# The order of the scan's end, and the residual after attention formed by token among the experts

## What was changed

At the scan's end: four buffers for the products with C in place of three; the matmuls of the values move from between the last sums to behind the mean of squares of the first norm; `D * u` is added one sum earlier; half of the residual's centring goes ahead of the last sum. Some of ScalarE's and GpSimd's side work is planned one to four states later, `D * u` about three earlier, and the variance of z plus epsilon goes from VectorE to GpSimd.

At attention's end: GpSimd makes `woc`, which is Wo less its mean over the output channels, in the room of the down weights; the matmuls with `woc` and one addition of `x2sb` (the centred input of attention plus the centred bias) give the centred input of the experts at once. tanh(g) goes into `ctx`. The residual itself is formed by token in `YOUT`, from `x2b` and from `ctx` times Wo, between the groups of experts. The router's eight columns stand ahead of the first group's weights; its own load and tile are gone, and the variance follows the first group.

```diff
 YLAG = 4
+PBS = 4
...
         hb = sb("hb", [P, 3, 2, L])
-        w13s = sb("w13s", [P, K2, GROUPS, 2 * INTER])
+        w13s = sb("w13s", [P, K2, E + GROUPS * 2 * INTER])
         w2s = sb("w2s", [P, MM, D])
...
         sp = sb("sp", [P, 3, 2, L])
-        pb = sb("pb", [P, 3, 2, OWN])
+        pb = sb("pb", [P, PBS, 2, OWN])
         xzs = sb("xzs", [P, 2, L])
...
         ctx = sb("ctx", [P, SLOTS, P])
-        x3 = sb("x3", [P, K2, P])
+        x2sb = sb("x2sb", [P, K2, P])
+        wos = sb("wos", [P, SLOTS])
+        wom = sb("wom", [P, SLOTS])
+        negm = sb("negm", [P, 1])
+        woc = raw_dn[:, 0:SLOTS * D].rearrange("p (s d) -> p s d", s=SLOTS)
         bT = sb("bT", [P, K2, P])
...
                     loaded(g, "csb_a" if n < C_FIRST else "csb_b")
-                    if n >= 3:
-                        g.wait_ge(sem["yacc"], n - 2)
+                    if n >= PBS:
+                        g.wait_ge(sem["yacc"], n - PBS + 1)
                     c = csb[:, n, :].rearrange("p (a l) -> p a l", a=1).to_broadcast([P, 2, OWN])
-                    g.tensor_tensor(pb[:, n % 3], hb[:, n % 3, :, L - OWN:], c, ALU.mult).then_inc(sem["p"], 1)
+                    g.tensor_tensor(pb[:, n % PBS], hb[:, n % 3, :, L - OWN:], c, ALU.mult).then_inc(sem["p"], 1)
                 yield T["y"]
...
                     g.tensor_scalar(kT[:, v, :, MAIN:], khat[:, :, MAIN:], con[:, c + 1:c + 2], con[:, cb + 1:cb + 2], ALU.mult, ALU.add).then_inc(sem["kT"], 1)
+                g.wait_ge(sem["woc_sum"], 2)
+                g.wait_ge(sem["down"], 2)
+                g.tensor_tensor(woc, wo[:, :, :], wom[:, :].rearrange("p (s a) -> p s a", a=1).to_broadcast([P, SLOTS, D]), ALU.add).then_inc(sem["woc"], 1)
                 g.wait_ge(sem["x2"], 2)
...
                     g.tensor_scalar(x2b[:, k, :], x2[:, k, :], gbv[:, k:k + 1], None, ALU.add).then_inc(sem["x2b"], 1)
+                g.wait_ge(sem["negm"], 2)
+                g.wait_ge(sem["x2s"], 2)
+                for k in range(K2):
+                    g.tensor_scalar(x2sb[:, k, :], x2s[:, k, :], gbv[:, k:k + 1], negm[:, :], ALU.add, ALU.add).then_inc(sem["x2sb"], 1)
                 g.wait_ge(sem["lv"], 1)
...
                 g.wait_ge(sem["pool_const"], 1)
+                g.wait_ge(sem["zstat"], 4)
+                g.tensor_scalar(zv[:, :], zmv[:, :, 1], LN_EPS, None, ALU.add).then_inc(sem["zvar"], 1)
                 g.wait_ge(sem["zvar"], 1)
...
                     a.activation(gbv[:, k:k + 1], ps[:, VBB, k:k + 1], ACT.Identity, scale=tg[:, 1:2], bias=gbo[:, k:k + 1]).then_inc(sem["gbv"], 1)
+                a.wait_ge(sem["negm"], 1)
+                a.activation(negm[:, :], ps[:, VBB, K2:K2 + 1], ACT.Copy).then_inc(sem["negm"], 1)
                 a.wait_ge(sem["mxT"], 1)
...
-                squared(X3C, sq3, "sq3", "x3c", "bT")
+                for k in range(K2):
+                    a.wait_ge(sem["bT"], k + 1)
+                    a.activation(sq3[:, k, :], bT[:, k, :], ACT.Square).then_inc(sem["sq3"], 1)
                 a.wait_ge(sem["r_half"], 1)
-                a.wait_ge(sem["lg"], 1)
-                a.activation(rt[:, 0], ps[:, LG, 0:E], ACT.Tanh, scale=r_half[:, :]).then_inc(sem["lg_tanh"], 1)
+                a.wait_ge(sem["h13"], 1)
+                a.activation(rt[:, 0], ps[:, GB[0], 0:E], ACT.Tanh, scale=r_half[:, :]).then_inc(sem["lg_tanh"], 1)
                 for g in range(GROUPS):
...
                         a.wait_ge(sem["hg"], g - NG + 1)
-                    a.activation(mth[:, g % NG, :], ps[:, GB[g % NG], 0:INTER], ACT.Silu, scale=r3[:, :]).then_inc(sem["m_silu"], 1)
+                    a.activation(mth[:, g % NG, :], ps[:, GB[g % NG], h1_at(g):h1_at(g) + INTER], ACT.Silu, scale=r3[:, :]).then_inc(sem["m_silu"], 1)
                     for i, (c0, c1) in enumerate(BATCHES):
...
                 step_sizes(1)
-                v.wait_ge(sem["zstat"], 4)
-                v.tensor_scalar(zv[:, :], zmv[:, :, 1], LN_EPS, None, ALU.add).then_inc(sem["zvar"], 1)
                 for e in range(2):
...
                 loaded(v, "csb_b")
-                v.wait_ge(sem["yacc"], n - 2)
+                v.wait_ge(sem["yacc"], n - PBS + 1)
                 v.wait_ge(sem["h"], NS)
                 c = csb[:, n, :].rearrange("p (a l) -> p a l", a=1).to_broadcast([P, 2, OWN])
-                v.tensor_tensor(pb[:, n % 3], hb[:, n % 3, :, L - OWN:], c, ALU.mult).then_inc(sem["p_last"], 1)
+                v.tensor_tensor(pb[:, n % PBS], hb[:, n % 3, :, L - OWN:], c, ALU.mult).then_inc(sem["p_last"], 1)
                 v.wait_ge(sem["zg"], 1)
...
                 copied(X2C, x2s, "x2s", "x2c", "sq2")
+                loaded(v, "wo")
+                v.tensor_reduce(wos[:, :], wo[:, :, :], AX_X, ALU.add).then_inc(sem["woc_sum"], 1)
+                v.wait_ge(sem["woc_sum"], 1)
+                v.tensor_scalar(wom[:, :], wos[:, :], -1.0 / D, None, ALU.mult).then_inc(sem["woc_sum"], 1)
                 v.wait_ge(sem["scaled"], 2)
...
                         v.wait_ge(sem["rec_a"], s - 1)
-                    v.tensor_tensor(ctx[:, s, :], ps[:, PVB[s], 0:P], rec[:, s, :], ALU.mult).then_inc(sem["ctx"], 1)
+                    v.scalar_tensor_tensor(ctx[:, s, :], ps[:, PVB[s], 0:P], tg[:, 1:2], rec[:, s, :], ALU.mult, ALU.mult).then_inc(sem["ctx"], 1)
                 v.wait_ge(sem["zeros"], 3)
...
                     v.wait_ge(sem["wo_ps"], k + 1)
-                    v.wait_ge(sem["x2b"], k + 1)
-                    v.scalar_tensor_tensor(x3[:, k, :], ps[:, WOB[k], 0:P], tg[:, 1:2], x2b[:, k, :], ALU.mult, ALU.add).then_inc(sem["x3"], 1)
-                copied(X3C, bT, "bT", "x3c", "sq3")
+                    v.wait_ge(sem["x2sb"], k + 1)
+                    v.tensor_tensor(bT[:, k, :], ps[:, WOB[k], 0:P], x2sb[:, k, :], ALU.add).then_inc(sem["bT"], 1)
                 v.wait_ge(sem["var3"], 1)
...
                     gate = rt[:, 5, g - NSH:g - NSH + 1] if g >= NSH else r_gate[:, :]
-                    v.scalar_tensor_tensor(hg[:, g * INTER:g * INTER + INTER], ps[:, GB[g % NG], INTER:2 * INTER], gate, mth[:, g % NG, :], ALU.mult, ALU.mult).then_inc(sem["hg"], 1)
+                    v.scalar_tensor_tensor(hg[:, g * INTER:g * INTER + INTER], ps[:, GB[g % NG], h1_at(g) + INTER:h1_at(g) + 2 * INTER], gate, mth[:, g % NG, :], ALU.mult, ALU.mult).then_inc(sem["hg"], 1)
                 v.wait_ge(sem["r_gate"], 1)
...
                 pe.wait_ge(sem["duT"], 2)
+                def x_centred(c):
+                    loaded(pe, "xo")
+                    pe.matmul(ps[:, X1C[c], 0:P], cA, xT[:, c, :], start=True, stop=False)
+                    pe.matmul(ps[:, X1C[c], 0:P], cNJ, xT[:, 1 - c, :], start=False, stop=False)
                 for n in range(1, NS + YLAG):
...
                         k = n - YLAG
-                        if k == NS - YLAG:
-                            pe.wait_ge(sem["h"], NS - 2)
-                            for t in range(T2):
-                                mm = pe.matmul(ps[:, VB[0], t * D:t * D + D], kin[:, t, :], wkv[:, D:], start=True, stop=True)
-                            mm.then_inc(sem["v_ps"], 1)
-                            pe.matmul(ps[:, VB[1], 0:D], kin[:, 2, :], wkvd[:, D:], start=True, stop=True).then_inc(sem["v_ps"], 1)
+                        if k == NS - YLAG - 1:
                             pe.wait_ge(sem["ud"], 2)
...
                         if k == NS - 1:
+                            x_centred(0)
                             pe.wait_ge(sem["p_last"], 1)
...
                             pe.wait_ge(sem["p"], k + 1)
-                        pe.matmul(ps[:, YB, 0:D], ident, flat(pb[:, k % 3]), start=(k == 0), stop=(k == NS - 1)).then_inc(sem["yacc"], 1)
+                        pe.matmul(ps[:, YB, 0:D], ident, flat(pb[:, k % PBS]), start=(k == 0), stop=(k == NS - 1)).then_inc(sem["yacc"], 1)
                 yield T["y"] + 1
-                loaded(pe, "xo")
-                for c in range(K2):
-                    pe.matmul(ps[:, X1C[c], 0:P], cA, xT[:, c, :], start=True, stop=False)
-                    pe.matmul(ps[:, X1C[c], 0:P], cNJ, xT[:, 1 - c, :], start=False, stop=False)
+                pe.wait_ge(sem["h"], NS)
+                x_centred(1)
                 centred(yo, X1C, "yz", "x1c", False)
...
                 mean_square(VAR1, sq, "sq1", "var1")
+                pe.wait_ge(sem["h"], NS)
+                for t in range(T2):
+                    mm = pe.matmul(ps[:, VB[0], t * D:t * D + D], kin[:, t, :], wkv[:, D:], start=True, stop=True)
+                mm.then_inc(sem["v_ps"], 1)
+                pe.matmul(ps[:, VB[1], 0:D], kin[:, 2, :], wkvd[:, D:], start=True, stop=True).then_inc(sem["v_ps"], 1)
                 pe.wait_ge(sem["xn"], 1)
...
                     for k in range(K2):
-                        mm = pe.matmul(ps[:, WOB[k], 0:P], wo[:, s, k * P:k * P + P], ctx[:, s, :], start=(s == 0), stop=(s == SLOTS - 1))
```

(81 more changed lines are left out.)

## The computation

```python
# x (4, 256, 256), ctx (4, 256, 128)
x = x + tanh(g_xattn[0]) * scan_block(ctx, layernorm(x))
x = x + tanh(g_ffn[0]) * ffn(layernorm(x))
x = x + tanh(g_xattn[1]) * attention(layernorm(x), ctx)
x = x + tanh(g_ffn[1]) * experts(layernorm(x))

def scan_block(ctx, z):                # 256 channels, 16 states
    u = silu(conv4(ctx @ in_proj.T) + conv_b)
    dt, B, C = split(u @ x_proj.T)     # dt = softplus(dt @ dt_proj.T + b)
    state[t] = state[t - 1] * exp(dt[t] * A) + dt[t] * u[t] * B[t]
    y[t] = sum_n state[t, n] * C[t, n] + D * u[t]
    return y * silu(z)

def ffn(x):                            # weights rounded to float8 values
    return (silu(x @ gate * gs) * (x @ up * us)) @ down * ds

def attention(x, ctx):                 # 16 heads of 16; q and k normed per head
    q = ln(x @ Wq + bq)
    c = softmax(q @ ln(k_main).T / 4) @ v_main + softmax(q @ ln(k_dca).T / 4) @ v_dca
    return c @ Wo + bo

def experts(X):                        # 8 experts of 176, best 2, and 2 shared
    scores = sigmoid(X @ gate_w.T)
    g = the two best by scores + router_bias, made to sum to one
    return sum_e g[e] * (silu(X @ W1[e]) * (X @ W3[e])) @ W2[e] + shared(X)
```

## The kernel as it stood

| | before |
|---|---|
| time, median of 2 (lowest to highest) | 106.42 us (106.0 to 106.83) |
| profiled execution: time, and span of the slowest core | 106.49 us, 104.1 us |
| spans of cores 0 to 7 | 104.0, 101.9, 104.1, 103.8, 104.1, 103.9, 101.4, 102.7 us |
| granted clock of cores 0 to 7 | 0.984, 1.000, 0.984, 0.984, 0.984, 0.984, 1.000, 1.000 |

### Its profile

How to read it: one execution, slowest core, us unless ns; L and a number is a source line. 1 busy time by engine, 2 the same in 40 slices (tenths; PEclk the granted TensorE clock), 3 DMA queues, 4 the chain that set the end, 5 groups by cost and what they waited for, 6 DMA issues and landing times.

```text
span 103.9 us, 1945 instructions; the slowest of 8 cores (101.4 to 104.1 us)
## 1 busy us (share of the span) xinstructions
PE 92.9 (89%) x728; PEld 78.3 (75%) x728; DVE 57.1 (55%) x113; ACT 60.2 (58%) x145; POOL 48.2 (46%) x66
## 2 busy tenths in 40 slices
PE   5999999899999989949998799568999999999990
PEld 4778586889999768929998699356998766776870
DVE  1019579989689995688732304791373286213101
ACT  1346998999999699388554147016864143505410
POOL 7101999999988693799999300800000200000000
PEclk9999999999999999995799999999999999999999
DMA  1989922899999999830000000000000000000001
GB/s 39 242 220 306 321 92 39 176 295 312 326 329 304 350 342 354 310 144 0 0 0 0 0 6 0 0 0 0 6 6 0 0 0 0 0 0 0 0 0 50
DMA packets 3080, 11.87 MB, mean 114 GB/s; under 512 B 488, under 2 KB 1016, under 8 KB 2688
## 3 DMA queue, kind: packets, MB, share of 16 engines
q1 hardware_dynamic: 2768, 11.41, 35.0%
q10 hardware_dynamic: 304, 0.35, 1.4%
HBM read 11.62 MB, written 0.14 MB: 113 GB/s over the span
## 4 chain that ended last, share of the span: by engine, by line
PE 60%; ACT 23%; DVE 10%; issue 3%; POOL 1%; DVEq 0%
PE ps L1136 12%; ACT dA L573 9%; PE ps L995 7%; PE ps L1126 6%; PE ps L872 5%; PE ps L1076 3%; DVE hb L740 3%; DVE cv L690 3%; PE ps L1008 2%; PE ps L982 2%; ACT sp L614 2%; PE ps L1064 2%; PE ps L1083 2%; PE ps L1033 2%; PE ps L1118 1%
## 5 line engine op out<-in xcount | busy, mean ns | idle before, releaser
L740 DVE TENSOR_TENSOR_SCAN hb<-dA,ps 128x512 f32<-128x512 f32 x15 | 17.2, 1201 | 1.7 <-ACT dA L573 1.2
L573 ACT ACTIVATE dA<-dt_sb,negA 128x255 f32<-128x255 f32 x30 | 13.1, 504 | 1.2 <-DVE hb L740 1.2
L963 PEld LDWEIGHTS ps<-diag,duT 128*128 128x128 f32 x96 | 12.2, 191 | 2.1 <-issue 1.0
L963 PE MATMUL ps<-diag,duT 128*128 128x128 f32 x96 | 12.6, 277 | 0.6 <-ACT duT L577 0.5
L1136 PE MATMUL ps<-w13s,bT 128*128 128x352 f32 x40 | 12.6, 461 | 0.0
L360 POOL TENSOR_TENSOR pb<-hb,csb 128x256 f32<-128x256 f32 x15 | 10.7, 726 | 2.1 <-DVE hb L740 2.0
L1136 PEld LDWEIGHTS ps<-w13s,bT 128*128 128x128 f32 x40 | 7.4, 190 | 3.4
L982 PE MATMUL ps<-pb,cst 128*128 128x256 f32 x32 | 9.2, 383 | 0.4 <-POOL pb L360 0.4
L324 POOL TENSOR_SCALAR mags<-mags 128x512 f32<-128x512 f32 x4 | 6.0, 1490 | 7.2 <-ACT mags L606 7.2
L561 ACT ACTIVATE raw_gu<-ps,r 128x176 f32<-128x176 f32 x10 | 4.1, 407 | 8.3 <-PE ps L1136 8.3
L995 PE MATMUL ps<-xn,raw_gu 128*128 128x128 f32 x48 | 7.3, 326 | 1.3 <-DVE xn L757 1.3
(11 more groups left out here) (223 smaller groups left out, 196.7 us busy)
## 6 DMA issues: line engine op xcount, KB each, us to landing
w13s<-in_w SPq DMA_DIRECT2D x2, 1760.0 KB, 19.3
w2s<-in_w SPq DMA_DIRECT2D x1, 1792.0 KB, 26.1
raw_gu<-in_w_gu SPq DMA_DIRECT2D x3, 512.0 KB, 9.4
raw_dn<-in_w_dn SPq DMA_DIRECT2D x1, 768.0 KB, 11.4
csb<-c_rows SPq DMA_DIRECT2D x1, 704.0 KB, 7.8
wo<-in_w_o SPq DMA_DIRECT2D x1, 512.0 KB, 12.7
con<-in_cons SPq DMA_DIRECT2D x1, 406.0 KB, 10.1
csb<-c_rows SPq DMA_DIRECT2D x1, 320.0 KB, 5.6
```

What stands on the lines that cost most here:

```text
L573: a.activation(dA[:, n % 3, e, 1:L], dt_sb[:, e, 1:L], ACT.Exp, scale=negA[:, e, n:n + 1]).then_inc(sem["dA"], 1)
L740: v.tensor_tensor_scan(flat(hb[:, n % 3]), flat(dA[:, n % 3]), ps[:, input_bank(n), :], 0.0, ALU.mult, ALU.add).then_inc(sem["h"], 1)
L963: mm = pe.matmul(to, duT[:, t, e * P:e * P + P], diag[:, t, DIAG.index(n), :], start=True, stop=True)
```

## Expected

TensorE was taken as behind at the scan's end and without gaps among the experts. 106.4 - 1.5 (scan's end) - 1.4 (clock) is 103.5, without the clock 104.9; between them 103.8 us, range 102.7 to 105.2.

## Measured

The kernel now needs 1.7% less time.

| | before | changed |
|---|---|---|
| time, median (runs) | 106.76 us (10) | 104.98 us (11) |
| ratio, 95% interval | | 0.9828 [0.9769, 0.9887] |
| profiled execution, time | 106.49 us | 105.14 us |
| spans of cores 0 to 7 | see above | 101.7, 101.3, 102.7, 103.2, 101.6, 101.5, 101.5, 101.5 us |
| granted clock of cores 0 to 7 | see above | 1.0, 0.983, 1.0, 0.967, 0.983, 1.0, 1.0, 1.0 |

What follows compares the result with a forecast made beforehand.

Steps and rivals of the forecast that it cites:

- the three terms: Whole kernel: scan's end 1.5 us off, clock of gate and up 1.4 us off, experts nil.
- the forecast's own case to the other side: Whole kernel: the clock falls on one core all the same, the experts lose a few tenths; 105.0 us, within 2%.
- The scan's end: 1.5 us forecast: Scan's end: 1.15 us from the last product's earlier start, some 0.4 from the residual's half, less any hold by VectorE's roundings.
- The forecast's 0.4 us for half of the residual's centring: Scan's end: some 0.4 us saved because this half no longer follows the last sum.
- VectorE's roundings: Scan's end: roundings ahead of xn, the normed input, may hold back part of the 1.5 us; no size given.
- The clock: 1.4 us forecast at two in three: Gate and up: 1.4 us of the 1.6 counted, limited by the slowest core of full clock; two chances in three.
- if the clock stays up, 1.6 us go there: Gate and up: with the gap ahead filled and full clock on all cores, 48 instructions take 5.62 us, not 7.25.
- Attention's output and the experts: nil forecast: Attention's end and experts: a start some 2.65 us sooner is offset by 2.61 us of added TensorE work; net nil.
- 2.65 us sooner: Experts: their first matmul, before at 81.99 us, starts this much sooner without the centring and the router's turn.
- The 2.61 us of added matmuls: Experts: TensorE also carries the variance (0.44), the residual (0.44) and four products of ctx with Wo (1.73).

## Looking back

### Why the prediction came out as it did

**The main cause.** The gain rests on two parts of the change, and with either left out it was gone. The first was forecast: the values' three matmuls (1.29 us) were taken off the end of the scan and put where TensorE waited ahead of gate and up. The scan's output y then came sooner, and the 48 matmuls of gate and up took 5.62 us on all cores, where five of eight had taken 7.25 at a lowered clock. Moved alone onto the kernel before, they gave 1.1 us on every core of full clock, but a time ratio of only 0.9922 [0.9887, 0.9956], because the clock fell later instead and cost more there. With them alone put back, the changed kernel is at 0.9998 [0.9962, 1.0034] of the kernel before. The second was not forecast: the small matmuls of the bias's mean and the wait for them, between the two halves of attention's scores, place that later fall where it costs less. The changed kernel without them is at 1.0038 [0.9956, 1.0121]. These three runs are on a chip on which the changed kernel itself was not run; its own ratio, 0.9828 [0.9769, 0.9887] and 0.989 [0.9788, 0.9993] on another chip, is set beside theirs.

The time of the changed kernel, 104.98 us for a forecast of 103.8 and a range of 102.7 to 105.2, lies at the range's upper end, since two of the three terms were too large. It came out as the forecast's own case to the other side, 105.0 us, said: the clock falls all the same, and the experts lose a little. That the range holds it owes something to luck, since what made the later fall cheap stood in no term. (Two chances in three of 1.4 us would also have given 104.0 and not 103.8.)

**The scan's end: 1.5 us forecast, 0.59 measured.** The forecast read the wait of the last product with C (1.27 us, 0.13 after) rightly, as the move alone shows: it brought 1.16 us up to y. What was left out is the same diff's re-planning of GpSimd: an operation of 1.49 us, which rounds a piece of the down weights, moved from two states earlier to just ahead of the last two products that GpSimd makes. TensorE's sums then waited for those products, and y came 0.62 us later than it could. With that one operation put behind the products, the changed kernel took 0.62 us less at full clock, and its time was 103.99 us, 0.9774 [0.9702, 0.9846] of the kernel before. The forecast's 0.4 us for half of the residual's centring came out as 0.07 at most: with that operation out of the way, y came 1.48 us after the last scan, and 1.46 with the values moved alone, and gate and up came 3.90 us behind y in place of 3.97. With the residual's first half gone from there, TensorE's centring of y began 0.40 us after y's first half in place of 0.58, and by its third matmul 0.07 us of that were left. The forecast had feared that VectorE's roundings would hold the normed input of gate and up; they did not: it starts 0.03 us after ScalarE's last operation on the norm's scale, before and after the change.

**The clock: 1.4 us forecast at two in three.** The step "if the clock stays up, 1.6 us go there" was right for its stage: 5.62 us on all cores where five had 7.25, and 7.25 again on five of eight when the values' matmuls were put back. It was wrong as a term of the sum, because it took the fall of the clock for a property of that gap. On some cores the clock fell later, in attention: on the slowest core of the profiled execution it was 0.62 and 0.52 in two stretches of 4 us. From the first silu of the convolution to the output, two cores with one fall in the scores lost 0.8 and 0.9 us and the slowest core, with a longer one, 1.97 (91.71 us, less 89.74, the mean of the five of full clock), against 1.6 for the fall in gate and up. With the values moved alone, where the fall comes behind the scores, it cost 1.4 and 2.8 us; in the changed kernel without the bias's mean, at the same place, 1.4 and 2.9. Part of the difference is a wait: behind the scores TensorE waits for VectorE's maxima, 0.66 us at full clock, and scores at half clock run into that wait. The slowest core was almost always one whose clock had fallen: its granted clock read 0.983 or less in nine of ten executions of the changed kernel (0.996 in the tenth) and 0.984 in ten of eleven of the kernel before (0.997 in the other). Of the 1.8 us, 0.85 stand at full clock; the other 0.9 by subtraction is what falls cost less now. On the second chip, where the ratio gives 1.2 us, the same subtraction leaves 0.3. That split is worked out, not isolated.

The page "TensorE: Matmul & The Clock Gate" of the Trainium skill, in "What's actually happening", says that a monitor sets this clock by how busy the array has been. No run here contradicts that, but the busy time in the profile did not foretell a fall: with TensorE's waits filled, 7.98 of the 8 us up to the microsecond of the fall were busy on one core, and the clock fell on seven of eight.

**Attention's output and the experts: nil forecast, 0.13 us lost.** The first group was to start 2.65 us sooner and started 2.51 sooner: the forecast took its start before from the chain of waits (81.99 us), where the timeline has 81.85. The 2.61 us of added matmuls were 2.64. A chain shortened by what is then issued as more work on the engine that bounds the next stage brings nothing. The making of the centred Wo on GpSimd (1.89 us) and the mean of the bias cost no time at full clock: the 2.51 us are all of what attention's end was shortened by (2.95 to 0.44 us), and without the mean of the bias it was 89.71 us from the first silu to the output for 89.72.

**What the forecast did not name.** Up to the end of the last scan the changed kernel is 0.39 us ahead. Moving the variance of z to GpSimd is not the reason: with that alone the kernel took 1.0047 [1.0012, 1.0081] of the time before, with the first scan 0.70 us sooner and the fourth 0.44 us later behind GpSimd's first product. By elimination it is ScalarE's re-planned side work: VectorE's waits for ScalarE's decays shrank from 1.20 us to 0.21 and 0.30. That was not run alone.

### What to carry to other kernels

Read every engine's queue at the place where a change speeds one up: here 0.62 of 1.16 us were lost to one GpSimd operation that the same diff moved in front of the products feeding TensorE's sums. Compare stages on cores at the same granted clock, from a common event, since spans of different cores hide a microsecond of late start. And do not book the return of a lowered clock as a gain before the rest of the kernel is read: ask where it will fall next, and what the engine does there: here a single fall cost 0.9 us where a wait behind it took up a part, and 1.4 us behind that wait.

### What the runs showed of the hardware

- The granted clock fell at different places for small changes of TensorE's order, to about half each time: in gate and up (7.25 us for 5.62), in the scores (0.57 to 0.62 over 4 us), behind them (0.50 to 0.66), and once ahead of the scans (0.50 from 10 to 12 us). It was full (0.999 or more) in 31% of 32 core records with idle matmuls in the waits, in 46% of 24 with the changed kernel on that chip, and in 72% of 32 with GpSimd's operation later.
- Which cores were hit went with the time of the first silu, counted from the core's own first instruction. In the two profiled executions of the changed kernel the five cores whose clock fell had it at 8.92 us or sooner, the eleven others at 9.01 or later; in that of the kernel before the five that fell had it from 8.97 to 9.35 and the three others at 8.30, 8.68 and 9.54. Why was not tried.
- A VectorE operation on 128x2 elements took 0.80 us while GpSimd was in its 4.77 us of diagonal matrices, where one on 128x1 took 0.15 us with GpSimd idle; the same work on GpSimd took 0.23. The page "SBUF — State Buffer" of the Trainium skill, in "Who interferes with whom", says that a tensor_scalar of VectorE in a two-port mode and a GpSimd operation lock each other out of a shared pair of ports for a whole instruction. The two rows agree with that; no run here shows in which mode the operation ran.
